# Mixture of heads: bias operands padded to 128 rows, and a new order of some transfers, VectorE and GpSimd steps

### What does this kernel compute?

```python
gates = _topk_gates(x @ gate_w, 2)              # 2 of 8 heads for each token
q = (einsum('bsd,edh->bseh', x, q_w) + q_b) * HD ** (-0.5)
k, v = x @ k_w + k_b, x @ v_w + v_b
scores = einsum('bqeh,bkh->beqk', q, k)
rel_s = einsum('bqeh,rh->beqr', q, rel_table)
scores = scores + take_along_axis(rel_s, rel_idx[None, None], axis=-1)
p = softmax(scores, axis=-1)
ctx = einsum('beqk,bkh->bqeh', p, v)
out = einsum('bqeh,ehd,bqe->bqd', ctx, o_w, gates)
return out + einsum('bqe,ed->bqd', gates, o_b)
```

### Which lines change?

`qb_wide`, `qb_rows`, `ob_rows`, `picks` and `picks_t` are widened from 64 to 128 rows, the added ones zero (one more memset on GpSimd ahead of the steps). On the sync queue the shifted band is read before the masks. On VectorE the normalised x comes before the maxima, and the low part of the queries before the second spread. On ScalarE both halves of the exponentials come behind the high part of the queries. On GpSimd the deviations come before the second half of the gathers.

```diff
--- before.py
+++ after.py
@@ -713,9 +713,9 @@
         qw = [sb("qw_hi", [P, EA * HD], F32R), sb("qw_lo", [P, EA * HD], F32R)]
         kw = [sb("kw_hi", [P, HD], F32R), sb("kw_lo", [P, HD], F32R)]
         rel = [sb("rel_hi", [P, 2 * P], F32R), sb("rel_lo", [P, 2 * P], F32R)]
-        qb_wide = sb("qb_wide", [P, ROW_TILES, 2 * PICKS])
-        qb_rows = sb("qb_rows", [2 * PICKS, ROW_TILES, HD])
-        ob_rows = sb("ob_rows", [2 * PICKS, HALVES, DIM])
+        qb_wide = sb("qb_wide", [P, ROW_TILES, P])
+        qb_rows = sb("qb_rows", [P, ROW_TILES, HD])
+        ob_rows = sb("ob_rows", [P, HALVES, DIM])
         rel_near = sb("rel_near", [P, 2 * P])
         k_bias = sb("k_bias", [P, 2])
         row_base_in = sb("row_base_in", [P, HALVES, CHOICES], I32)
@@ -733,8 +733,8 @@
         xt_lo = [sb(f"xt_lo{i}", [P, SEQ], F32R) for i in range(2)]
         router = Router(lambda n, s, d=F32: sb("r_" + n, s, d), lambda n: sem("r_" + n), HALVES, EA, experts)
         shares = [sb(f"shares{i}", [P, HALVES, CHOICES]) for i in range(4)]
-        picks = sb("picks", [P, 2, ROW_TILES, EA])
-        picks_t = [sb(f"picks_t{i}", [2 * PICKS, P]) for i in range(5)]
+        picks = sb("picks", [P, P // PICKS, ROW_TILES, EA])
+        picks_t = [sb(f"picks_t{i}", [P, P]) for i in range(5)]
         picked_bf = sb("picked_bf", [PICKS, P], BF16)
         masks = [sb(f"masks{i}", [P, HALVES, CHOICES, EA, P], BF16) for i in range(3)]
         q_index = [sb(f"q_index{i}", [P, ROW_TILES], U32) for i in range(2)]
@@ -766,7 +766,7 @@
         left_ps = pb("left_ps", [P, ROW_TILES * P])
         right_ps = pb("right_ps", [P, ROW_TILES * P])
         logit_ps = q_ps[1][:, 0:HALVES * EA].rearrange("p (h e) -> p h e", h=HALVES)
-        picks_ps = x_ps[0:2 * PICKS, SEQ:SEQ + P]
+        picks_ps = x_ps[:, SEQ:SEQ + P]
         queries_ps = q_ps[0][:, :].rearrange("p (k t) -> p k t", k=CHOICES)
         context_ps = left_ps[:, :].rearrange("p (h k t) -> p h k t", h=HALVES, k=CHOICES)
 
@@ -828,7 +828,7 @@
                              q_rows[h][:, :]).then_inc(rows_written[h], 16)
 
             sp.wait_ge(loaded, loads)
-            sp.wait_ge(s["cleared"], 6)
+            sp.wait_ge(s["cleared"], 7)
             for h in range(HALVES):
                 for k in range(CHOICES):
                     at = PICKS + (h * CHOICES + k) * EA
@@ -839,10 +839,10 @@
                     masks_out(t + 1)
                 if has(t):
                     band_out(t)
+                if has(t):
+                    shifted_band(t)
                 if has(t + 1):
                     masks_in(t + 1)
-                if has(t):
-                    shifted_band(t)
                 if has(t + 2):
                     rows_out(t + 2, 0)
                     rows_out(t + 2, 1)
@@ -850,6 +850,7 @@
         @block.gpsimd
         def _(pool):
             pool.memset(qb_wide[:, :, :], 0.0).then_inc(s["cleared"], 1)
+            pool.memset(picks[:, :, :, :], 0.0).then_inc(s["cleared"], 1)
             pool.iota(row_base_in[:, :, :], pattern=[[P * EA, HALVES], [0, CHOICES]], base=0, channel_multiplier=EA).then_inc(s["cleared"], 1)
 
             def deviations(b):
@@ -905,10 +906,10 @@
                     pool.sem_inc(s["cleared"], 1)
                 if has(t - 1):
                     weigh(t - 1)
+                if has(t + 3) and t > -3:
+                    deviations(t + 3)
                 if has(t + 1):
                     gather(t + 1, 1)
-                if has(t + 3) and t > -3:
-                    deviations(t + 3)
                 if has(t + 2):
                     keys_low(t + 2)
                 if has(t + 2):
@@ -1014,11 +1015,10 @@
                     keep_queries(t + 2, 1)
                     keep_queries(t + 2, 2)
                     keep_queries(t + 2, 3)
-                if has(t):
-                    exponentials(t, 0)
                 if has(t + 1):
                     queries_high(t + 1)
                 if has(t):
+                    exponentials(t, 0)
                     exponentials(t, 1)
                 if has(t + 3):
                     turned_x(t + 3)
@@ -1026,7 +1026,7 @@
                     turned_picks(t + 2)
                 if t == -3:
                     act.wait_ge(s["qb_turned"], 1)
-                    act.activation(qb_rows[:, :, :].rearrange("r i d -> r (i d)"), right_ps[0:2 * PICKS, :], ACT.Copy).then_inc(s["qb_ready"], 1)
+                    act.activation(qb_rows[:, :, :].rearrange("r i d -> r (i d)"), right_ps[:, :], ACT.Copy).then_inc(s["qb_ready"], 1)
 
         @block.vector
         def _(dve):
@@ -1141,7 +1141,7 @@
                                   ALU.subtract).then_inc(s["rel_ready"], 1)
                 dve.tensor_tensor(k_bias[:, i:i + 1], w["k_b"][:, 0:1], w["rel_t"][:, at:at + 1],
                                   ALU.add).then_inc(s["rel_ready"], 1)
-            dve.wait_ge(s["cleared"], 2)
+            dve.wait_ge(s["cleared"], 3)
             dve.tensor_copy(row_base[:, :], row_base_in[:, :, :].rearrange("p h k -> p (h k)")).then_inc(s["row_base_ready"], 1)
             for i in range(ROW_TILES):
                 ins = dve.tensor_copy(qb_wide[:, i, i * EA:(i + 1) * EA], w["q_b"][:, :])
@@ -1168,14 +1168,14 @@
                     spread_first(t - 1)
                 if has(t + 2):
                     share(t + 2)
+                if has(t + 3) and t > -3:
+                    norm_out(t + 3)
                 if has(t):
                     maxima(t)
-                if has(t + 3) and t > -3:
-                    norm_out(t + 3)
+                if has(t + 1):
+                    queries_low(t + 1)
                 if has(t - 1):
                     spread_second(t - 1)
-                if has(t + 1):
-                    queries_low(t + 1)
 
         @block.tensor
         def _(pe):
@@ -1296,7 +1296,7 @@
             turn_x(0)
             pe.wait_ge(s["qb_placed"], 1)
             for i in range(ROW_TILES):
-                mm = pe.transpose(right_ps[0:2 * PICKS, i * P:(i + 1) * P], qb_wide[:, i, :], ident[:, :])
+                mm = pe.transpose(right_ps[:, i * P:(i + 1) * P], qb_wide[:, i, :], ident[:, :])
             mm.then_inc(s["qb_turned"], 1)
             pe.wait_ge(loaded, loads)
             pe.wait_ge(s["split"], 3)
```

### What does the profiler show before the change?

The page is one execution under the profiler, slowest core; times in us unless marked ns, Lnnn a source line. Parts: engine busy times, 40 slices in busy tenths (PEclk is TensorE's granted clock), DMA queues, the critical chain, the costliest instruction groups (busy, mean ns, idle before and its releaser), DMA issues. The chain is left out here.

```text
span 1457.5 us, 29041 instructions
## 1 busy us (share of the span) xinstructions
PE 1174.0 (81%) x10121; PEld 855.0 (59%) x10121; DVE 775.8 (53%) x2238; ACT 660.0 (45%) x1396; POOL 517.7 (36%) x672
## 2 busy tenths in 40 slices
PE   3999999976899999974999969999999411099991
PEld 2555555535688878754888835555554311099990
DVE  3566656524566666543566445555553313067773
ACT  2466666544555555521433325555555311065550
POOL 3422233005555555413333033223310155735551
PEclk9999999997899999996999959999999555599996
DMA  4543234202455445516920034322330011122216
GB/s 145 196 157 122 105 132 141 82 2 103 167 169 171 170 160 171 169 58 208 335 87 1 1 123 145 113 103 104 124 128 7 3 33 34 49 74 75 74 56 184
DMA packets 96927, 163.31 MB, mean 112 GB/s; under 512 B 10616, under 2 KB 69184, under 8 KB 90320
## 3 DMA queue, kind: packets, MB, share of 16 engines
q1 hardware_dynamic: 86608, 141.60, 29.0%
q0 software_dynamic: 8672, 19.07, 4.2%
q10 hardware_dynamic: 1504, 0.79, 0.2%
HBM read 81.88 MB, written 79.00 MB: 110 GB/s over the span
## 5 line engine op out<-in xcount | busy, mean ns | idle before, releaser
L384 DVE TENSOR_REDUCE a_seg_max<-a_ring 128x6 f32<-128x768 f32 (+1 forms) x256 | 219.6, 858 | 196.2 <-PE a_ring L521 196.2
L328 ACT ACTIVATE a_probs<-a_ring 128x768 f32<-128x768 f32 (+1 forms) x256 | 186.5, 729 | 191.4 <-PE a_ring L531 191.4
L265 POOL TENSOR_TENSOR a_qk_rows<-a_qk,a_qk_rows 128x256 fp32r<-128x256 f32 x64 | 45.3, 728 | 340.3 <-ACT a_qk_rows L301 340.3
L521 PE MATMUL a_ring<-a_strips 31*128 31x256 f32 x1024 | 135.8, 344 | 4.6 <-DMA a_strips<-strip_scratch 4.6
L531 PE MATMUL a_ring<-a_strips 32*128 32x256 f32 x1024 | 129.3, 330 | 0.2 <-DMA a_strips<-a_neg_max_t 0.2
L551 PE MATMUL a_o_ps<-a_probs,a_v_aug 128*32 128x128 f32 (+2 forms) x2048 | 126.3, 319 | 0.0
L521 PEld LDWEIGHTS a_ring<-a_strips 31*128 31x128 f32 x1024 | 80.7, 194 | 67.2 <-issue 61.3
L506 PE MATMUL a_ring<-a_mask_s,ident_bf 128*128 128x256 bf16 (+1 forms) x512 | 108.5, 296 | 0.1
L512 PE MATMUL a_ring<-a_mask_t,ident_bf 128*128 128x256 bf16 (+1 forms) x512 | 102.8, 283 | 4.4 <-DVE a_seg_max L384 2.5
L1865 POOL DMA_INDIRECT returned<-ffn_y_rows,ffn_back_index x78 | 74.6, 957 | 82.0 <-DVE ffn_y_rows L2052 69.8
L893 POOL DMA_INDIRECT moa_q_pick<-query_rows,moa_q_index x64 | 63.4, 991 | 97.9 <-issue 89.4
(11 more groups left out here) (335 smaller groups left out, 3007.3 us busy)
## 6 DMA issues: line engine op xcount, KB each, us to landing
a_strips<-strip_scratch SPq DMA_DIRECT2D x32, 1024.0 KB, 4.8
strip_scratch<-a_qk_rows SPq DMA_DIRECT2D x96, 256.0 KB, 2.8
slots<-blank SPq DMA_DIRECT2D x8, 2210.0 KB, 20.6
query_rows<-moa_q_rows SPq DMA_DIRECT2D x32, 512.0 KB, 3.1
moa_masks<-mask_scratch SPq DMA_DIRECT2D x16, 1024.0 KB, 5.8
moa_band_in<-band_scratch SPq DMA_DIRECT2D x32, 192.0 KB, 3.0
ffn_slot_in<-slots SPq DMA_DIRECT2D x39, 130.0 KB, 2.2
band_scratch<-moa_band SPq DMA_DIRECT2D x16, 256.0 KB, 3.8
```

Of the source, the lines that this page charges most:

```text
L328: act.activation(probs[u % 2][:, lo:lo + 2, :], ring[slot_of["t", u, half]][:, :, cfg.t_at:cfg.t_at + W], ACT.Exp, scale=scale).then_inc(p ...
L384: dve.tensor_reduce(seg_max[:, lo:lo + 2, u % GROUPS, :], src, mybir.AxisListType.X, ALU.max, negate=True).then_inc(s_reduced, 1)
L521: mm = pe.matmul(s_ps[:, j, (1 - late) * SEQ:(2 - late) * SEQ], rows[:, 0, late * P:(late + 1) * P], rows[:, 1, :], start=False, stop=(lat ...
```

### What were the times without the change?

| what | value |
|---|---|
| median of 3 runs (lowest to highest) | 1466.58 us (1463.94 to 1467.27) |
| profiled execution: time, span | 1459.29 us, 1457.5 us |
| granted TensorE clock over the span | 0.905 |
| busy over the span: TensorE, VectorE, ScalarE, GpSimd | 81%, 53%, 45%, 36% |
| low part of the queries (L1106), 16 of them | first starts at 358.6 us, last at 629.8 us |
| two exponentials of one half (L990) | 483.73 to 484.63 us |
| masks in, 1024 KB; band in, 192 KB | 5.8 us; 3.0 us to landing |

### Faster or slower?

Run time went up by 1.4%.

The changed kernel takes 1485.5 us (median of 4, 1480.72 to 1487.86) against 1465.26 us (median of 4, 1460.03 to 1467.27). The ratio is 1.0135, 95% interval 1.0111 to 1.0158: 20 us slower, where a saving of 22 us was forecast.

The account below looks back on a forecast made before the run. TensorE was taken to bound the mixture of heads. Padding's 32 us over 16 steps, or 16 us after waits for the weighting, gave a chosen saving of 22 us: 1445 us, range 1431 to 1459.

Parts of the forecast that it names:

- Padding takes 2.0 us a step off TensorE: Mixture of heads: equal operand heights shorten turned queries and projection halves by 2.0 us a step, 32 us over 16 steps.
- TensorE will wait about 1 us a step for the weighting, whose exponentials and factors move back: Mixture of heads: weighting some 1.1 us later, TensorE waits about 1 us a step, leaving 16 us of gain in all.
- The shifted band need not share its way with the masks, which keeps the step short: Sync queue: band apart from masks keeps maxima in time for a shorter step; saving taken between 16 and 32 us.
- The masks beside the query rows delay the first gather, and that holds the weighting: 1475 us, unlikely, since transfers have some microseconds of room: Slower case: late first gather holds weighting on GpSimd, over 2.5 us lost a step, 1475 us; slower by over 0.2%: 0.06.

### Why was the prediction wrong: the transfers beside the masks were taken to have room?

- **Main cause.** The change makes the kernel 1.35% slower (1485.5 against 1465.26 us), because the sync queue now reads the masks (1024 KB) behind the shifted band instead of ahead of it. So they run beside the query rows (the queries of all heads on their way to memory, 2 x 512 KB) and the gathers (GpSimd's fetches of the chosen rows). With this one swap undone the changed kernel took 1445.95 us, 39.6 us less. With the masks left late, but a quarter of their bytes, it took 1448.89 us. VectorE, which reads the masks, hardly waited for them (3.0 us in 200), so the harm is mainly to the transfers beside them.
- **Why that costs so much.** In a slow step the masks took 9.5 us, the gather issued just ahead of them 7.9 us, and the first half of the query rows 9.1 us. With the masks first, and all else as in the change, such a gather took 5.1 us and these rows 4.9. TensorE waited 3.3 us for the late gather. The first gathers of the next batch wait for the rows, and stand ahead of the weighting (probabilities times their factors) in GpSimd's list. From 400 to 600 us TensorE's waits rose from 1.1 to 22.7 us (11.2 for the weighting, 8.4 ahead of the turned queries), and the granted clock fell from 1.00 to 0.932 on average, another 13.6 us.
- **"Padding takes 2.0 us a step off TensorE": right.** Sixteen passes that alternated between 64 and 128 rows took 3.24 us and now take 1.78, and TensorE's work in a step fell from 18.0 to 16.0 us. But it isn't a gain by itself: with the padding alone the kernel took 1463.22 us against 1464.3, since TensorE then waited 15.2 us in 200 for the normalised x, which came behind the maxima on VectorE.
- **"TensorE will wait about 1 us a step for the weighting, whose exponentials and factors move back": right in size by luck.** With the masks put first, the step was 16.96 us; the sum had 17.1 (18.1 - 2.0 + 1.0). There TensorE's waits came to 11.3 us in 200, 1.0 us a step. But only 3.5 of them, 0.3 us a step, were for the weighting; 5.9 were for the band's copy on VectorE, which the prediction had not named. The 1445 us forecast is what this kernel takes, not the changed one.
- **"The shifted band need not share its way with the masks, which keeps the step short": the step that failed.** The band did land sooner (2.6 us instead of 3.0), but the megabyte had to go somewhere, and where it went two transfers with less room were waiting. What the band was spared was counted, and what the rows and gathers were charged was priced at nothing; it came to 39.6 us.
- **"The masks beside the query rows delay the first gather, and that holds the weighting: 1475 us, unlikely, since transfers have some microseconds of room": this was the mechanism in the main**, and all slower outcomes had a chance of 0.06. The second gathers, which the turned queries wait for, were late as well. The room was that of the kernel before, and the same change had used it up. From 400 to 600 us the last gather landed 1.6 us (median) ahead of the turned queries in the kernel before, 0.9 us with the padding alone, 1.2 us with only the deviations moved ahead of the second gathers, and 0.15 us with the whole change except that the masks stayed first.
- **How the parts combine.** With the masks late, putting the second gathers back ahead of the deviations gave 1476.47 us, and putting the orders of ScalarE and VectorE back gave 1478.23 us. Each is worth some 7 to 9 us there. GpSimd's order alone, in the kernel before, made it 0.3% slower (1467.69 us, ratio 1.0032, interval 1.0011 to 1.0054). The ring that these orders lengthen is: weighting, deviations, gathers, turned queries, exponentials, next weighting. In one slow step it took 515.83 - 494.64 = 21.2 us.
- **Open.** The masks' swap alone in the kernel before was not run, so it is not shown that it needs the company of the other parts to cost this much. Whether the late rows or the late gathers cost more was not separated; with the gathers moved ahead, the wait changed place and only 9 us came back, which points to the rows. The new engine orders without the padding were not run, so it is not shown how the 18 us of gain with the masks first divide between orders and padding.

### What carries over to other kernels?

When the order of transfers changes, list every transfer in flight at the new place with its bytes and who waits for it, not only the one that moves ahead; the large one with the latest reader belongs where nothing urgent follows it. Room read from the present kernel has to be read again with the other parts of the change in place: here the last gather's went from 1.6 to 0.15 us without the masks being moved at all. Undo one part at a time before giving up a bundle: here one swap hid a gain of 18 us.

### What did the runs show of the hardware that was not expected?

- A change of operand height costs TensorE time at every turn: two passes of 128 columns took 0.42 us when passes of 64 and of 128 rows alternated, and 0.22 us when all had 128. Zero rows cost nothing in the matmul: 0.38 us each for two passes of 64 real and 64 zero rows, like those of 128.
- Waits can cost more than themselves. After that of 3.3 us, passes of the turned queries that took 0.22 us for two took 0.43 us from 510.06 us on, so at 1.2 GHz, and those of the relative scores were at full speed again at 514.8 us. The Trainium skill, page "TensorE: Matmul & The Clock Gate", section "What's actually happening", calls the throttled clock the default that activity releases; the granted clock agrees, at 0.93 from 480 to 520 us here and at 1.00 with the masks put first.
- Waits and clock do not go hand in hand. With the padding alone TensorE waited 19.2 us in 200, up to 3.1 us at a time, and the windows stayed at 0.97 to 1.00. In the unpadded kernel with the deviations ahead of the second gathers it waited 0.6 us in 200, and the windows lost 5.2 us to the lower level. Why it fell there was not found.
- The landing time of a small transfer depends on what is issued after it. In the kernel before the first gather of a pair took 2.5 us (488.46 us), and the second, begun at 489.75 us, 6.2 us beside the masks issued at 490.17. In the changed kernel the gather of 500.73 us was begun before the masks were issued at 501.07 and still took 7.9 us.
- A quarter of the masks' bytes still took 5.4 us to land (median, 440 to 600 us; 3.9 to 5.9), against 7.0 for all of them (5.2 to 9.5): bytes alone do not set the landing time when other transfers are in flight.
